# Attention inside a transformer block: other places for the score maxima, repeated matmuls early, and a last chunk with seven banks

## What was changed

The max units are placed by estimated time instead of by half-step: each half-step and each unit gets a weight, and the margin of 10 half-steps becomes one of 10000 in the same weights. The matmuls of each max unit of chunks 0 and 1 are issued four times, those of units that fall within chunks 0 to 3 twice; each repeat writes the same values over the last. In the last chunk, the scores use seven banks (three of `st_ps` and the four that the max units no longer need), the scores of heads 2 and 3 are issued twice, and the V products of a step follow whole after its four scores.

```diff
--- before.py
+++ after.py
@@ -370,10 +370,11 @@
 GROUP_STEPS = sum(chunk_steps(c) for c in range(NCH))
 STEPS = G * GROUP_STEPS
 EARLY = 2
+WARMING = 4
 SLOTS_Q = 5
 SLOTS_K = NCH + 2
 AHEAD = 2
-MARGIN = 10
+MARGIN = 10000
 
 
 def step0(n):
@@ -394,18 +395,58 @@
     return n // NCH * GROUP_UNITS + sum(len(max_units(c)) for c in range(n % NCH))
 
 
+def first_query(n, b):
+
+    return max(0, b - TPC * (n % NCH)) * P
+
+
+def half_weight(n, b, half, before):
+
+
+    width = CH - first_query(n, b)
+    weight = 110 + width // 2 + (130 if b >= TPC * (n % NCH) else 0)
+    if before is not None:
+        q0, q1 = max(first_query(*before), half * CH // 2), (half + 1) * CH // 2
+        weight += 250 + 7 * (q1 - q0) // 4 if q0 < q1 else 0
+    return weight
+
+
+def unit_weight(n, i):
+
+    kc, j, hp = max_units(n % NCH)[i]
+    return 70 + 2 * ((j + 1) * P if kc == n % NCH else CH)
+
+
+def bisect_right(places, x):
+
+    return sum(1 for place in places if place <= x)
+
+
 def max_plan():
 
 
-    deadlines = [(2 * step0(n) - MARGIN, max_unit0(n + 1)) for n in range(AHEAD, CHUNKS)]
-    at, done = 0, max_unit0(AHEAD)
+    starts, at = {}, [0]
+    before = None
+    for n in range(CHUNKS):
+        starts[n] = at[-1]
+        for b in range(chunk_steps(n % NCH)):
+            for half in range(2):
+                at.append(at[-1] + half_weight(n, b, half, before))
+            before = (n, b)
+    done = [0]
+    for n in range(CHUNKS):
+        for i in range(len(max_units(n % NCH))):
+            done.append(done[-1] + unit_weight(n, i))
+    deadlines = [(starts[n] - MARGIN, max_unit0(n + 1)) for n in range(AHEAD, CHUNKS)]
+    here, m = 0, max_unit0(AHEAD)
     after = {}
     while deadlines:
-        knot = max(deadlines, key=lambda d: (d[1] - done) / (d[0] - at))
-        for m in range(done, knot[1]):
-            after.setdefault(at + (m - done) * (knot[0] - at) // (knot[1] - done), []).append(m)
+        knot = max(deadlines, key=lambda d: (done[d[1]] - done[m]) / (d[0] - here))
+        for unit in range(m, knot[1]):
+            place = here + (done[unit] - done[m]) * (knot[0] - here) // (done[knot[1]] - done[m])
+            after.setdefault(bisect_right(at, place) - 1, []).append(unit)
         deadlines = [d for d in deadlines if d[0] > knot[0]]
-        at, done = knot
+        here, m = knot
     return after
 
 
@@ -456,6 +497,8 @@
         kit = Kit(nc, ctx)
         SLOTS_ST, SLOTS_P = 3, 3
         PLAN = max_plan()
+        LAST = CHUNKS - 1
+        LAST_UNIT = step0(LAST) * HPG
         v_sb = kit.sb("a_v", [P, NT, V_PITCH])
         for s in range(EARLY, SLOTS_Q):
             operands.q_sb.append(kit.sb(f"a_q{s}", [P, HP, CH]))
@@ -474,6 +517,14 @@
         st_ps = kit.ps("a_st_ps", [P, SLOTS_ST, CH])
         mx_ps = [kit.ps(f"a_mx_ps{s}", [P, HH, CH]) for s in range(2)]
         ot_ps = kit.ps("a_ot_ps", [P, CH])
+
+        def scores_bank(u):
+
+
+            slot = (u - LAST_UNIT) % (SLOTS_ST + 4)
+            if u < LAST_UNIT or slot < SLOTS_ST:
+                return st_ps[:, (u if u < LAST_UNIT else LAST_UNIT + slot) % SLOTS_ST, :]
+            return mx_ps[(slot - SLOTS_ST) // 2][:, (slot - SLOTS_ST) % 2, :]
 
         zeros_ready = kit.sem("a_zeros_ready")
         table_zeroed = kit.sem("a_table_zeroed")
@@ -575,7 +626,8 @@
                 rows = slice(a * HALF, (a + 1) * HALF)
                 return nc.tensor.matmul(out, eye_halves[rows, half, :], mask[rows, half, :], start=False, stop=half == 1)
 
-            def max_unit(n, i):
+            def max_unit(n, i, times=1):
+
 
                 m = max_unit0(n) + i
                 g, c = divmod(n, NCH)
@@ -590,17 +642,20 @@
                 if m >= 2:
                     pe.wait_ge(max_reduced, m - 1)
                 k0 = k_no % SLOTS_K * CH
-                for a in range(HH):
-                    rows = slice(a * HALF, a * HALF + ROWS)
-                    last = nc.tensor.matmul(mx_ps[m % 2][:, a, 0:width],
-                                            q_sb[n % SLOTS_Q][rows, hp, j * P:(j + 1) * P].bitcast(F32R),
-                                            k_sb[rows, hp, k0:k0 + width].bitcast(F32R), start=True, stop=not diagonal)
+                for time in range(times):
+                    for a in range(HH):
+                        rows = slice(a * HALF, a * HALF + ROWS)
+                        last = nc.tensor.matmul(mx_ps[m % 2][:, a, 0:width],
+                                                q_sb[n % SLOTS_Q][rows, hp, j * P:(j + 1) * P].bitcast(F32R),
+                                                k_sb[rows, hp, k0:k0 + width].bitcast(F32R), start=True,
+                                                stop=not (diagonal and time == times - 1))
                 for half in range(2 if diagonal else 0):
                     for a in range(HH):
                         last = add_mask(mx_ps[m % 2][:, a, width - P:width], mask_q, a, half)
                 last.then_inc(max_ready, 1)
 
-            def scores(n, b, h):
+            def scores(n, b, h, times=1):
+
                 g, c = divmod(n, NCH)
                 u = (step0(n) + b) * HPG + h
                 j = b - TPC * c
@@ -608,12 +663,19 @@
                 hp, a = divmod(h, HH)
                 k0 = (g * NCH + b // TPC) % SLOTS_K * CH + b % TPC * P
                 rows = slice(a * HALF, a * HALF + ROWS)
-                if u >= SLOTS_ST:
+                bank = scores_bank(u)
+                if u >= LAST_UNIT + SLOTS_ST + 4:
+                    pe.wait_ge(probs_ready, u - SLOTS_ST - 4 + 1)
+                elif u >= LAST_UNIT + SLOTS_ST:
+                    pe.wait_ge(max_reduced, G * GROUP_UNITS)
+                elif u >= SLOTS_ST:
                     pe.wait_ge(probs_ready, u - SLOTS_ST + 1)
-                last = nc.tensor.matmul(st_ps[:, u % SLOTS_ST, q0:CH], k_sb[rows, hp, k0:k0 + P].bitcast(F32R),
-                                        q_sb[n % SLOTS_Q][rows, hp, q0:CH].bitcast(F32R), start=True, stop=(j < 0))
+                for time in range(times):
+                    last = nc.tensor.matmul(bank[:, q0:CH], k_sb[rows, hp, k0:k0 + P].bitcast(F32R),
+                                            q_sb[n % SLOTS_Q][rows, hp, q0:CH].bitcast(F32R), start=True,
+                                            stop=(j < 0 or time < times - 1))
                 for half in range(2 if j >= 0 else 0):
-                    last = add_mask(st_ps[:, u % SLOTS_ST, q0:q0 + P], mask_k, a, half)
+                    last = add_mask(bank[:, q0:q0 + P], mask_k, a, half)
                 last.then_inc(scores_ready, 1)
 
             def pv(n, b, half):
@@ -638,17 +700,24 @@
 
             for n in range(AHEAD):
                 for i in range(len(max_units(n))):
-                    max_unit(n, i)
+                    max_unit(n, i, 4)
             before = None
             n_max, i_max = AHEAD, 0
             for n in range(CHUNKS):
                 pe.wait_ge(rows_in[n % SLOTS_Q], (n // SLOTS_Q + 1) * ROWS_LOAD)
                 for b in range(chunk_steps(n % NCH)):
+                    if n == LAST:
+                        for h in range(HPG):
+                            scores(n, b, h, 1 + h // 2)
+                        for half in range(2):
+                            pv(*before, half)
+                        before = (n, b)
+                        continue
                     for half in range(2):
                         for h in (2 * half, 2 * half + 1):
                             scores(n, b, h)
                         for _ in PLAN.get(2 * (step0(n) + b) + half, ()):
-                            max_unit(n_max, i_max)
+                            max_unit(n_max, i_max, 2 if n < WARMING else 1)
                             i_max += 1
                             if i_max == len(max_units(n_max % NCH)):
                                 n_max, i_max = n_max + 1, 0
@@ -674,7 +743,7 @@
                         act.wait_ge(scores_ready, s * HPG + h + 1)
                         if h == 0 and s >= SLOTS_P:
                             act.wait_ge(pv_done, s - SLOTS_P + 1)
-                        nc.scalar.activation(probs[s % SLOTS_P][:, h, q0:CH], st_ps[:, (s * HPG + h) % SLOTS_ST, q0:CH],
+                        nc.scalar.activation(probs[s % SLOTS_P][:, h, q0:CH], scores_bank(s * HPG + h)[:, q0:CH],
                                              ACT.Exp).then_inc(probs_ready, 1)
                         if n > 0 and b == 1 and h == 0:
                             copy_out(n - 1)
```

## The program it belongs to

```python
B, T, C = x.shape                       # 1, 4096, 256
nh, hd = (NUM_HEAD, C // NUM_HEAD)      # 16, 16
attn = jnp.einsum('bhqd,bhkd->bhqk', q, k) / jnp.sqrt(jnp.float32(hd))
bias = slopes[:, None] * (jnp.arange(T, dtype=jnp.float32) - (BLOCK_SIZE - 1))
attn = attn + bias[None, :, None, :]
causal = jnp.tril(jnp.ones((T, T), dtype=bool))
masked = jnp.where(causal[None, None], attn.astype(jnp.float32), jnp.finfo(jnp.float32).min)
probs = jax.nn.softmax(masked, axis=-1)
out = jnp.einsum('bhqk,bhkd->bhqd', probs, v)
```

## Baseline

| | |
|---|---|
| time, median of 3 runs | 2376.1 us (2368.68 to 2378.16) |
| profiled execution: its own time, its span | 2380.45 us, 2378.6 us |
| PE (matmul) busy | 2178.4 us, 92% |
| DVE (VectorE) busy | 1626.1 us, 68% |
| ACT (ScalarE) busy | 1402.1 us, 59% |
| max-unit reductions on DVE (L692) | 1152, 1274.4 us, mean 1133 ns |
| exponentials on ACT (L677) | 2304, 1172.8 us |
| mean granted TensorE clock | 0.901 |

### Its profile

One profiled execution on the slowest core, in us unless ns is written; L12 is line 12 of the kernel. 1 busy time (PEld: TensorE's weight loads), 2 busy tenths in 40 slices (PEclk: granted clock), 3 DMA queues, 4 the chain that ended last, 5 costly groups with the idle time before them and its releaser, 6 DMA issues. The chain is left out here.

```text
span 2378.6 us, 46660 instructions
## 1 busy us (share of the span) xinstructions
PE 2178.4 (92%) x17834; PEld 1050.8 (44%) x17835; DVE 1626.1 (68%) x2499; ACT 1402.1 (59%) x2757; POOL 201.0 (8%) x262
## 2 busy tenths in 40 slices
PE   8779999999999999999999999999979499999990
PEld 5434433344433343444334444333258366666650
DVE  5376988988899788898888899981038333333336
ACT  3314676778788688778778778877645211111115
POOL 1000000000000000000000000000005511111110
PEclk9855998999999899999989999987567599999995
DMA  7623221224332224311102200000044211111116
GB/s 259 230 75 106 68 67 60 73 74 125 96 92 66 67 68 94 83 44 56 40 28 79 59 25 7 7 6 6 1 146 151 79 42 44 44 48 45 44 40 212
DMA packets 145010, 175.80 MB, mean 74 GB/s; under 512 B 29632, under 2 KB 106960, under 8 KB 144816
## 3 DMA queue, kind: packets, MB, share of 16 engines
q1 hardware_dynamic: 134848, 152.30, 21.4%
q0 software_dynamic: 9984, 20.99, 2.8%
HBM read 81.99 MB, written 92.27 MB: 73 GB/s over the span
## 5 line engine op out<-in xcount | busy, mean ns | idle before, releaser
L677 ACT ACTIVATE a_p<-a_st_ps 128x512 f32<-128x512 f32 (+3 forms) x2304 | 1172.8, 560 | 425.3 <-PE a_st_ps L613 208.3
L692 DVE TENSOR_REDUCE a_part_max<-a_mx_ps 128x2 f32<-128x1024 f32 (+3 forms) x1152 | 1274.4, 1133 | 214.8 <-PE a_mx_ps L576 135.2
L633 PE MATMUL a_ot_ps<-a_p,a_v 128*32 128x256 f32 (+1 forms) x8704 | 736.2, 413 | 24.5 <-ACT a_o L667 24.5
L613 PE MATMUL a_st_ps<-a_q,a_k 52*128 52x512 f32 (+3 forms) x2304 | 605.8, 505 | 3.9 <-ACT a_p L677 3.8
L595 PE MATMUL a_mx_ps<-a_k,a_q 52*128 52x512 f32 (+3 forms) x2304 | 502.4, 423 | 43.6 <-POOL a_v L504 21.9
L613 PEld LDWEIGHTS a_st_ps<-a_q,a_k 52*128 52x128 f32 x2304 | 241.1, 194 | 498.4 <-ACT a_p L677 473.9
L633 PEld LDWEIGHTS a_ot_ps<-a_p,a_v 128*32 128x32 f32 x8704 | 177.1, 111 | 354.1 <-issue 205.0
L595 PEld LDWEIGHTS a_mx_ps<-a_k,a_q 52*128 52x128 f32 x2304 | 240.3, 198 | 78.7 <-DVE a_part_max L692 52.2
L1286 ACT ACTIVATE e_act_gate<-e_gate_ps 128x512 f32<-128x512 f32 x71 | 42.4, 597 | 338.8 <-PE e_gate_ps L1230 338.8
L1317 DVE TENSOR_TENSOR e_hidden<-e_up_ps,e_act_gate 128x512 f32<-128x512 f32 x71 | 49.1, 692 | 184.8 <-PE e_up_ps L1230 184.8
L508 POOL DMA_DIRECT2D maxima<-a_max_turned x32 | 23.7, 740 | 1335.6 <-DVE a_max_turned L709 1297.9
(11 more groups left out here) (136 smaller groups left out, 1129.0 us busy)
## 6 DMA issues: line engine op xcount, KB each, us to landing
table_x<-a_zeros SPq DMA_DIRECT2D x37, 1032.0 KB, 6.3
w<-L_ffn_W SPq DMA_DIRECT2D x24, 512.0 KB, 3.9
e_xs<-table_x SPq DMA_DIRECT2D x71, 129.0 KB, 2.4
q_parts<-p_parts SPq DMA_DIRECT2D x16, 512.0 KB, 3.4
k_parts<-p_parts SPq DMA_DIRECT2D x16, 512.0 KB, 2.9
a_q<-q_parts SPq DMA_DIRECT2D x64, 128.0 KB
a_k<-k_parts SPq DMA_DIRECT2D x64, 128.0 KB
o_heads<-a_o SPq DMA_DIRECT2D x32, 256.0 KB, 5.3
```

Of the source, the lines that this page charges most:

```text
L613: last = nc.tensor.matmul(st_ps[:, u % SLOTS_ST, q0:CH], k_sb[rows, hp, k0:k0 + P].bitcast(F32R), q_sb[n % SLOTS_Q][rows, hp, q0:CH].bitca ...
L633: last = nc.tensor.matmul(ot_ps[32 * h:32 * h + 32, q0:q1], v_sb[:, b, VW * h:VW * h + 32], probs[s % SLOTS_P][:, h, q0:q1], start=(b == 0 ...
L677: nc.scalar.activation(probs[s % SLOTS_P][:, h, q0:CH], st_ps[:, (s * HPG + h) % SLOTS_ST, q0:CH], ACT.Exp).then_inc(probs_ready, 1)
L692: nc.vector.tensor_reduce(part_max[:, :, hp, j, kc], mx_ps[m % 2][:, :, 0:width], AX.X, ALU.max).then_inc(max_reduced, 1)
```

## Measured

New time over old: 1.031, so slower.

The change made the kernel slower: 2445.8 us (median of 4 runs, 2443.2 to 2455.7) against 2372.7 us (4 runs) for the kernel before in the same session, a ratio of 1.031 with a 95% interval of 1.028 to 1.035. The profiled execution took 2443.2 us, its span 2441.4 us. Runs of one kernel spread by some per cent: a ratio, as a rule, leaves out those more than 1.5% above the fastest of their kernel, while a median holds all.

A forecast was written before the change was run, and what follows sets the result against it. The prediction took TensorE at half clock to bound the last chunk, with ScalarE setting the pace after the change. Terms: 2376 - 39 (last chunk) + 19 (repeats) - 22 (dips and filling) = 2334 us, range 2288 to 2386.

The forecast's parts named there:

- the new places of the max units: Attention: placing maxima by time evens out short diagonal steps; with three half-clock dips credited and better filling, -22 us.
- The last chunk: Last chunk: added matmul work holds full clock, ScalarE sets the pace, 32 steps of about 2.25 us, 39 us saved.
- The early repeats: Start and chunks 0 to 3: clock rises 80 us sooner, giving back about 18 us; extra pairs cost 12 and 25; net +19.
- The dips at the start of chunks 5, 14, 22 and 30: One half-clock dip per group, some 20 us long, costs about 6 us; three dips credited within the -22 us.
- The other side: Repeats don't lift the clock: last chunk +25 us, early pairs cost double, +40 us, about 2440 us; slower given 0.16.

## Looking back

### Why the prediction was wrong

The forecast was a gain to 2334 us, between 2288 and 2386; the kernel took 2445.8 us. Its terms, one by one:

- **The main cause: the new places of the max units, about half of it through loads of queries that come too late.** The forecast credited the new places with 22 us (dips of the clock that they would even out, and a little better filling). With the old places put back and all else as changed, the kernel took 2345.5 us, ratio 0.988 instead of 1.031: the new places cost about 104 us (79 us in one execution when put alone into the kernel before). This is the step that failed. The forecast looked at how evenly the units lie, and not at what a unit must wait for. There are five query slots, so the queries of chunk 12 (and of 20 and 28) can't be loaded before the last scores of chunk 7 (15, 23). The new places put the first max unit of the one right behind the last scores of the other. TensorE, whose order is fixed, stood still three times for about 9 us, 26.8 us together, where it had waited 0.2 us before. Within each of these waits the granted clock fell to 0.50, and it stayed there for 38 to 82 us.
- **The size of it.** With a sixth query slot and nothing else new, the waits were gone and the kernel took 2378.8 us, about 73 us less by the ratios. With the old places the sixth slot changed the ratio from 0.988 to 0.978, within the uncertainty; taken off at its face value, 50 us are left to the late loads. Conversely, the old even places with all units from chunk 8 on 7 half-steps earlier brought back three waits, 28.2 us together, and cost 57 us by the ratio on record, 38 us by the three faster runs and 27 us between the two profiled executions. So the late loads account for about 50 of the 104 us, with 27 and 73 as the bounds: 27 us are the standing still, and how much the slow clock behind it adds is not settled. The Trainium skill has the same chain on its page "TensorE: Matmul & The Clock Gate", section "HAM oscillation": waits for DMA between groups of matmuls throw the clock back and the next group starts slow. This trace agrees: 1.00 before the second wait, 0.52 over the 80 us after it.
- **What stays open.** The rest of the new places' cost comes without a wait for a load. With six slots in both kernels the new places took 2378.8 us and the old ones 2331.4 us, by the ratios 53 us apart, and in the profiled executions 52 us of that lie in the three stretches where one group of heads gives way to the next (950.4 against 898.3 us together). In each of them the clock stood near 0.50 for some 20 us with TensorE busy 19 us of the 20. The new places differ there in that a half-step has 0 to 3 units instead of one. Whether that is why the clock falls was not tried. It is not needed for it: with the old places and only the last chunk changed, one of these stretches took 319.1 us instead of 296, with the clock at 0.50 and 0.51 in parts of it.
- **The last chunk** was right in kind, and its gain a little larger than forecast: 72 us forecast, 60.3 us measured, from 106.9 us. In the kernel before with only the last chunk changed, the time fell by 42 us (ratio 0.982), against 39 us forecast. The clock stood at 1.00 and ScalarE became the bound, as forecast. A step came every 1.96 us and not 2.25 us: the forecast charged 1.08 us for two exponentials, while in an unbroken row they start 0.49 us apart. The chunk took 60.3 us in all six profiled kernels that have it so, and 106.9 and 107.7 us in the two that don't. Whether the doubled scores, the whole V products or the seven banks hold the clock was not taken apart.
- **The early repeats** were forecast to lose 19 us net: a clock that rises sooner, for more matmul work. Added to the new last chunk with the old places they cost 14 us by the medians (ratios 0.982 and 0.988), with overlapping intervals. The clock did rise sooner: from 125 to 235 us its mean was 0.53, 0.66 and 0.72 in the three profiled kernels without them and 0.82 to 0.96 in the five with them. The sum had the right sign and, as far as the runs can tell, the right size.
- **The dips at the start of chunks 5, 14, 22 and 30** seemed to vanish (18.5 us less in chunks 14, 22 and 30), which looks like the credit that was forecast. With the new places chunks 14 and 22 indeed took 72.7 or 72.8 us in all three profiled kernels. But with the old places they took 71.0 or 71.1 us in four cases and 79.6 or 79.7 us in the other four: the dip came in half of them without any change of place. So the new places may keep it away, for some 3 us a chunk on average, where about 6 us were forecast.
- **The other side** was foreseen with a wrong cause. The strongest way to a slower kernel was said to be that the repeats don't lift the clock, about 2440 us. But the clock did rise, early and in the last chunk; the 2445.8 us came from the changes of group, which the list did not contain. That the two figures lie so close is chance.

In ratios, step by step: the last chunk alone gives 0.982, the repeats bring it to 0.988, the new places to 1.031, of which the sixth slot takes back 0.031.

### What to carry to other kernels

When work is moved earlier in a fixed order, ask for each moved piece which buffer it needs, what frees that buffer and how long the refill takes; here 7 half-steps turned a wait of 0.2 us into three of 9 us. "Issue the DMA early, do compute, wait on its semaphore late", says the Trainium skill ("DMA: Bandwidth & Descriptors", "Rules for kernel authors"); with one more slot that held again, and the wait was 0. And look for the clock behind a stall of TensorE: removing these 26.8 us gave back 73 us, of which the sixth slot itself may be 23, though in one pair of executions 28.2 us of such waits cost only 26.6 us.

### What the runs showed of the hardware that was not expected

- A busy TensorE at half clock did not get its clock back soon: after the second wait it was busy for 76.49 of 80 us at a mean of 0.52, and in the last chunk before the change for 105 of 105 us at 0.50.
- Executions of one program differ by when the clock falls: the kernel with even places and late loads took 2372.8, 2394.7, 2404.7 and 2428.3 us at mean clocks of 0.928, 0.917, 0.912 and 0.902. Its three waits in the profiled one, 28.2 us together, were much like the 26.8 and 27.3 us of the other two kernels with late loads.
- The last chunk with more matmul work ran faster: with 6 scores matmuls in a step instead of 4, seven banks instead of three and whole V products, TensorE stood at 1.00 for 60 us, and the chunk took 60.3 us instead of 106.9 us. Which of the three does it is open.
